# Graph-layer gather loop: ScalarE's order of row words and distances, and gathers issued without a bound

## The edit

The indirect DMA that gathers the table rows no longer carries a bound on its indices. On ScalarE the three row words are emitted ahead of the edge exponential, alternating with the first distance and the spread; the second and third distances follow the edge exponential as one stage.

```diff
             @block.gpsimd
             def _(g):
-                last_node = g.to_reg(N - 1)
-
                 for b in range(NB):
                     if b >= RING:
                         g.wait_ge(room, b - RING + 1)
                     for i in range(GT * b, GT * b + GT):
                         g.indirect_dma_start(out=gath[:, (i + GT) % RS, :], out_offset=None, in_=table,
-                                             in_offset=bass.IndirectOffsetOnAxis(ap=idx_tab[:, i:i + 1], axis=0),
-                                             bounds_check=last_node, oob_is_err=False).then_inc(gathered[b % RING], 16)
+                                             in_offset=bass.IndirectOffsetOnAxis(ap=idx_tab[:, i:i + 1], axis=0)).then_inc(gathered[b % RING], 16)
...
                 own_rows((0, 2 * PER, 0), 0)
-                together(act, roots, [(3, rescale), (3, apart([0])), (3, own_first), (2, spread), (3, own_second), (4, edge_exp), (3, apart([1])), (3, own_third),
-                                       (3, apart([2])), (4, weigh), (-1, own_rows)], feed)
+                together(act, roots, [(3, rescale), (3, own_first), (3, apart([0])), (3, own_second), (2, spread), (3, own_third), (4, edge_exp), (3, apart([1, 2])),
+                                       (4, weigh), (-1, own_rows)], feed)
```

## The program it belongs to

```python
N, E, F_OUT = 6250, 100000, 256            # nodes, edges, features
Wh = xn @ W_w + W_b
e = Wh[col] @ a_w[:256] + Wh[row] @ a_w[256:] + a_b     # one score per edge
e = where(e > 0, e, 0.2 * e)
m = segment_max(e, row, N)
ex = exp(e - m[row])
h = segment_sum((ex / segment_sum(ex, row, N)[row])[:, None] * Wh[col], row, N)
x = x + relu(h) + mix(xn)                  # mix: linear attention and a 256-1024-256 feed-forward
x = x + moe(layernorm(x))                  # six experts, the best two of each token
```

## Baseline

| what | value |
|---|---|
| median of 3 runs | 2479.74 us (2478.77 to 2482.81) |
| profiled execution: own time, span | 2482.51 us, 2480.7 us |
| busy share of the span: TensorE, VectorE, ScalarE, GpSimd | 79%, 72%, 60%, 47% |
| gathers (L1297) in the trace | 812, the first between 740 and 760 us, none after 1,820 us |
| first and last row-number step of ScalarE (L1485) | 758.3 us, 1932.0 us |
| groups added up (L1399) after 1,820 us | 32 of 251 |
| TensorE, VectorE, ScalarE busy, 1,400 to 1,600 us | 182 us, 164 us, 172 us of 200 us |

### Its profile

The page is one execution under the profiler, slowest core; times in us unless marked ns, Lnnn a source line. Parts: engine busy times, 40 slices in busy tenths (PEclk is TensorE's granted clock), DMA queues, the critical chain, the costliest instruction groups (busy, mean ns, idle before and its releaser), DMA issues. The chain is left out here.

```text
span 2480.7 us, 49375 instructions
## 1 busy us (share of the span) xinstructions
PE 1969.5 (79%) x10273; PEld 1570.8 (63%) x10273; DVE 1774.5 (72%) x5447; ACT 1486.3 (60%) x4698; POOL 1168.2 (47%) x1089
## 2 busy tenths in 40 slices
PE   2888847588865888888889998988889664299997
PEld 1444436577753767776667776776667464288886
DVE  7877679989966768787778787887688663055553
ACT  3656457233314878787778888887788662133332
POOL 0000000011126777777777777777720077455555
PEclk9999967799977999999999999999999866599998
DMA  4200000011113444444444444444410355345553
GB/s 137 57 26 27 26 5 21 13 54 22 24 23 98 113 119 117 113 113 117 113 113 115 116 114 118 114 113 118 119 44 6 103 132 134 100 82 94 91 98 57
DMA packets 123278, 205.61 MB, mean 83 GB/s; under 512 B 34806, under 2 KB 77667, under 8 KB 122987
## 3 DMA queue, kind: packets, MB, share of 16 engines
q0 software_dynamic: 69648, 135.12, 23.1%
q1 hardware_dynamic: 48681, 59.88, 8.2%
q10 hardware_dynamic: 4658, 7.46, 1.1%
HBM read 146.67 MB, written 49.70 MB: 79 GB/s over the span
## 5 line engine op out<-in xcount | busy, mean ns | idle before, releaser
L1297 POOL DMA_INDIRECT area<-wh_table,area x812 | 821.5, 1012 | 259.8 <-issue 245.8
L1615 PE MATMUL bank<-area 128*126 x2008 | 506.3, 396 | 13.9 <-ACT area L1542 11.0
L1332 DVE TENSOR_SCALAR area<-iota_row,area 128x126 f32<-128x126 f32 x1004 | 354.9, 365 | 106.9 <-ACT area L1485 99.4
L1615 PEld LDWEIGHTS bank<-area 128*126 128x126 f32 x2008 | 371.9, 195 | 76.7 <-issue 25.4
L1528 ACT ACTIVATE area<-iota_row,area 128x126 f32<-128x126 f32 x753 | 290.9, 386 | 0.5
L2106 POOL DMA_INDIRECT out_dram<-area x108 | 170.5, 1579 | 157.8 <-DVE area L2167 141.0
L1542 ACT ACTIVATE area<-area 128x126 f32<-128x126 f32 x753 | 242.3, 385 | 0.0
L1399 DVE SCALAR_TENSOR_TENSOR acc_mem<-acc_mem,area,bank 125x258 f32 x251 | 121.2, 483 | 143.0 <-PE bank L1615 136.2
L517 POOL IOTA acc_mem<- 50x812 f32 x1 | 0.8, 807 | 453.3 <-DVE area L787 453.3
L1635 PE MATMUL bank<-area 128*128 128x250 f32 x800 | 202.1, 396 | 0.1
L1646 PE MATMUL bank<-area 128*125 128x256 f32 x800 | 201.6, 396 | 0.0
(11 more groups left out here) (396 smaller groups left out, 4267.1 us busy)
## 6 DMA issues: line engine op xcount, KB each, us to landing
area<-moe_rows SPq DMA_DIRECT2D x54, 264.0 KB, 2.7
area<-wh_table,area POOLq DMA_INDIRECT x812
area<-area SPq DMA_DIRECT2D x18, 388.5 KB, 3.4
wh_table<-area SPq DMA_DIRECT2D x50, 126.5 KB
xn<-in_x_dram SPq DMA_DIRECT2D x25, 250.0 KB
x_rows<-area SPq DMA_DIRECT2D x25, 250.0 KB
area<-x_rows ACTq DMA_DIRECT2D x24, 250.0 KB
area<-in_L_ffn_expert_w_dram SPq DMA_DIRECT2D x3, 1536.0 KB, 11.8
```

Of the source, the lines that this page charges most:

```text
L1297: g.indirect_dma_start(out=gath[:, (i + GT) % RS, :], out_offset=None, in_=table, in_offset=bass.IndirectOffsetOnAxis(ap=idx_tab[:, i:i + ...
L1332: ins = V.tensor_scalar(xm[:, b, t, :], iota_row[:, :], rowl[:, j % 10, t:t + 1], fetched(j, D)[:, t:t + 1], ALU.is_equal, ALU.mult)
L1615: last = T.matmul(bank[US][0:RW, 0:WROW], sm[:, b, t, :], gath[:, bass.ds(place + t, 1), 0:WROW].rearrange("p a w -> p (a w)"), start=(t = ...
```

## Timing with the edit

The edit saved 1.7% of the run time.

The kernel takes 2437.94 us (median of 8 runs, 2435.07 to 2444.61) against 2480.99 us before: ratio 0.9833, 95% interval 0.9819 to 0.9847, so 1.7% less: 43 us between the medians, 41 us by the ratio.

What follows compares the result with a forecast made beforehand. The prediction took GpSimd's gathers to pace the kernel where the change acts. Dropping the bound (16 us) plus ScalarE's new order (5 us) gave 2479.7 - 21 = 2,459 us, range 2,385 to 2,482 us.

Steps and rivals of the forecast that it cites:

- The gathers set the pace: On GpSimd, 812 gathers of 1,012 ns plus 259.8 us idle make 1,081 us, 1.33 us each, all before 1,820 us.
- Price of the bound, 0.02 us a gather, 16 us: GpSimd's test of every index: likeliest 0.02 us per gather, 16 us in all; each 0.01 us worth 8 us.
- The order is worth 5 us, behind the last gather only: On ScalarE, third row word fills the wait before the edge exponential: 0.15 us in 32 groups after gathers, 5 us.
- The saving is capped near 105 us, where TensorE takes over: Whole loop: 251 groups at some 4.3 us are 1,080 us instead of 1,185, so at most some 105 us saved.
- The other side, the spread 0.28 us later paces the ungathered groups, 9 us more: Spread behind two row words, 0.28 us later: 32 ungathered groups cost 9 us, gathers unchanged, 2,489 us; slower 0.11.

## Afterwards

### Why the prediction was right in direction and too small

The main cause of the outcome is the bound. Without it a gather occupies GpSimd 962 ns instead of 1,012 on average; there are 812 of them one behind the other, they paced the loop, and the last one starts 39.3 us earlier. With the bound dropped alone the kernel took 2444.95 us, 36 us under the kernel before; with ScalarE's order changed alone, 2478.84 us, 4 us under it by the ratio and not clear of zero.

- *The gathers set the pace.* Right. ScalarE's first step of a group sat idle 116.6 us until tiles were announced; with the gathers replaced by one plain load of as many bytes per four tiles and ScalarE's old order, this fell to 7.7 us and the kernel took 2384.38 us. The 1,081 us that were counted for the gathers include 13 us of idle time ahead of the first one; from the first start to the last they took 1,068 us, 1.32 us each.
- *Price of the bound, 0.02 us a gather, 16 us.* This is the step that was mis-sized: it measures 0.050 us, 40 us, two and a half times as much. No row of the kernel before priced it, and the two indirect writes that stood nearest said nothing: they are unlike in more than the bound. The Trainium skill, in "DMA: Bandwidth & Descriptors", section "SWDGE vs HWDGE vs iDMA", says that for DMAs issued from GpSimd a core there computes the descriptors in software. The trace agrees in so far as the same 128 rows took 53 ns less of GpSimd's own time without the bound (median 1,002 to 949 ns). Whether the price grows with the number of indices or is paid once for an instruction was not tried.
- *The order is worth 5 us, behind the last gather only.* The mechanism held: ScalarE waited longer for tiles with the new order, 126.5 instead of 116.6 us with the bound and 85.0 instead of 74.2 us without it, so what is saved in front of the gathers is waited away. The 0.15 us a group counted behind the last gather fits too: those groups took 4.16 us with the new order, 4.39 us (with the bound) and 4.30 us (without) with the old one, at a slightly lower granted clock of TensorE. For the whole kernel the order alone gave 4 us, with an interval from 8 us less to 0.5 us more: it fits 5 us but is not shown apart from zero. What the prediction left out is that the first row word now runs directly behind the rescale that it depends on. Where plain loads took the gathers' place, the new order took 2362.76 against 2384.38 us, 22 us or some 0.07 to 0.09 us for each of 251 groups: ScalarE's wait for the edge scores fell from 33.9 to 10.5 us in a stretch of 400 us, but the first row word waited 18.8 us more.
- *The saving is capped near 105 us, where TensorE takes over.* Only in part. Plain loads with the old order gave 97 us, at 4.28 us a group (4.3 had been used) and with TensorE busy 93% between 1,200 and 1,400 us. But with the new order, which is the change's own, they gave some 119 us at 4.20 us a group, so the cap lay higher, and at 4.28 us it was not TensorE alone that held the groups. The change stays far under it, so nearly all of each 0.05 us came through.
- *The other side, the spread 0.28 us later paces the ungathered groups, 9 us more.* Not so: with both changes TensorE did wait 3.0 us for the spread in four of the 24 groups behind the last gather, yet these groups took 4.16 us each with the order changed alone and 4.39 us before, and the kernel 2478.84 us, not 2,489.

### What to carry to other kernels

When a run of indirect DMAs on GpSimd paces a loop, every nanosecond of one is paid as often as it is issued; an option of the instruction, such as a bound on indices that are known to be in range, is then worth trying by itself. Reordering an engine that waits for the paced one bought little here, as its saved time turned into waiting for the next transfer; so first ask where saved time goes. And a pace read from two dozen groups at the end of a loop is a poor price for the whole loop: 0.23 us a group read there was 0.07 over 250 groups fed by plain loads.

### What the runs showed of the hardware

- The bound of an indirect gather of 128 rows of 1,036 bytes cost GpSimd 50 ns on average (1,012 to 962 ns); the idle time from one gather to the next, about 0.3 us, did not change with it.
- A plain load of 512 such rows took GpSimd 748 ns, less than one gather of 128 rows (949 ns), and landed 4.2 us (median) after its issue. Four gathers cost GpSimd 3.85 us without their gaps.
- ScalarE's first row word, which waits by a semaphore for the instruction directly ahead of it on the same engine, had 0.20 us of idle time before it (18.8 us in 95 groups). With plain loads that used up most of the ScalarE waiting that the new order had freed (23 us).
